# First expert layer, started inside the attention before it and ended inside the attention behind it, with its rows loaded six tiles ahead

## The diff under test

1. The gating is cut in two parts: 14 sequences (part 0) and 2 sequences (part 1). Part 0's transposes, logits, choice, slots and scaled rows are hooked into steps 15 and 16 of the rope attention; six of its scatters stand there on GpSimd ahead of the last norm. Part 1, the other 22 scatters of part 0 and the 4 of part 1 follow in the expert phase. Rows of part 1 that don't fit behind part 0's tiles go to further tiles, by some more operations in the chain.
2. The sorted rows are loaded into six buffers, up to six tiles ahead, in place of two.
3. The expert phase ends with the gathers of four sequences and the sums and norms of two. The other gathers (four sequences a step), sums and norms are hooked into steps -3 to 0 of the latent attention, which TensorE, VectorE and ScalarE enter when the last tile has its result and not when the last sequence is normed.
4. The scaled rows lie in the weight buffers of the second expert layer, whose weights are loaded behind the stores of the first one in place of at the start.

```diff
@@ -1058,12 +1060,18 @@
             for j in range(6):
                 if self.select and self.live(k):
                     causal(k, j)
+                if j == 0 and self.experts_first and k < 0:
+                    self.experts_first.pool_gathers(pool, k + 3)
                 if j == 0 and self.live(k - 1):
                     residual_rows(k - 1)
                 if j == 3 and self.kind == "latent" and self.live(k + 3):
                     latent_rows(k + 3)
                 if j == 4 and self.live(k - 1):
+                    if self.experts_after and k == self.last:
+                        self.experts_after.pool_early(pool, 0, 6)
                     norm(k - 1)
+            if self.experts_first and k < 0:
+                self.experts_first.pool_feed(pool, k + 3)
 
 
...
@@ -1310,6 +1320,8 @@
                         projections(k + 3)
                     if self.live(k + 1):
                         maxima(k + 1)
+                if self.experts_after and k >= B - 1:
+                    self.experts_after.pe_early(pe, j if k == B - 1 else 6 + j)
 
...
@@ -1411,6 +1423,12 @@
                         o_copy(k, 0)
                     if self.live(k + 3):
                         (latent_T_copy if latent else x_copy)(k + 3)
+                if self.experts_after and (k, j) == (B - 1, 5):
+                    self.experts_after.act_exponentials(act, 0)
+                if self.experts_first and j == 5 and -3 <= k <= 0:
+                    self.experts_first.act_feed(act, k + 4)
+                if self.experts_after and k == B:
+                    self.experts_after.act_early(act, j)
 
 
...
@@ -1552,6 +1570,12 @@
                         add_max(k + 1)
                     if self.live(k + 3):
                         products(k + 3, 0)
+                if self.experts_after and k >= B - 1:
+                    self.experts_after.dve_early(dve, j if k == B - 1 else 6 + j)
+                if self.experts_first and (k, j) == (self.first, 0):
+                    self.experts_first.dve_feed(dve, 0)
+                if self.experts_first and j == 3 and k < 0:
+                    self.experts_first.dve_feed(dve, k + 4)
 
 
...
     SLOTS = 256
+    ROWS_AHEAD = 6
...
+        self.xT = [c.rot[:].rearrange("p j l -> p (j l)"), c.xin[:].rearrange("p a t d -> p (a t d)")]
+        self.before = self.ready = self.cleared = None
+
+    def columns(self, part):
+
+        return (0, EARLY * T) if part == 0 else (EARLY * T, B * T)
+
+    def z(self, n):
+
+        return self.w["z"][n // (T * B // 2)][:, n // T % (B // 2), n % T, :]
+
+
+    def scatter(self, pool, first, last):
+        s, w = self.s, self.w
+        for n in range(first, last):
+            pool.wait_ge(s["za"], n + 1)
+            pool.indirect_dma_start(self.rows, bass.IndirectOffsetOnAxis(w["sli"][:, n:n + 1], 0), self.z(n), None)\
+                .then_inc(s["scat"], 16)
+
+    def pool_early(self, pool, first, last):
+        pool.wait_ge(self.cleared, 16)
+        pool.wait_ge(self.s["gate"], self.SLOT[0])
+        self.scatter(pool, first, last)
...
-                pool.wait_ge(s["zd"], q - w["z_act"] + 1)
-            pool.indirect_dma_start(self.rows, bass.IndirectOffsetOnAxis(w["sli"][:, n:n + 1], 0), w["z"][:, q, t, :],
-                                    None).then_inc(s["scat"], 16)
+        self.scatter(pool, 6, EARLY * T)
+        pool.wait_ge(s["gate"], self.SLOT[1])
+        self.scatter(pool, EARLY * T, B * T)
         pool.wait_ge(s["gate"], self.TILES)
         for j in range(self.NT):
             fetch(j)
         pool.wait_ge(s["out0"], 16 * ((self.NT + 1) // 2))
         pool.wait_ge(s["out1"], 16 * (self.NT // 2))
-
...
-            gather(q)
-        for g in range(4):
-            for q in range(4 * g + 4, min(4 * g + 8, B)):
-                gather(q)
-            scales(g)
+            self.gather(pool, q)
+        self.scales(pool, 0)
+        self.scales(pool, 1)
+
+    def gather(self, pool, q):
+        s, w, e = self.s, self.w, self.e
+        if q >= 4:
+            pool.wait_ge(e["res"].sem, e["res"].at(q - 4))
+        for t in range(T):
+            pool.indirect_dma_start(w["yt"][:, q % 4, t, :], None, self.made,
+                                    bass.IndirectOffsetOnAxis(w["sli"][:, 2 * q + t:2 * q + t + 1], 0))\
+                .then_inc(s[f"got{q % 4}"], 16)
+
+    def scales(self, pool, g):
+        w, e = self.w, self.e
+        first, last = self.FED[g]
+        at, count = slice(T * first, T * last), last - first
+        n = T * count
+        pool.wait_ge(e["mv"].sem, e["mv"].at(last - 1))
+        pool.tensor_tensor(w["ves"][:, at], w["mvs"][:, at, 1], w["epss"][:, 0:n], ALU.add).then_inc(e["ve"].sem, count)
+        pool.tensor_tensor(w["minus"][:, at], w["zeros"][:, 0:n], w["mvs"][:, at, 0], ALU.subtract).then_inc(e["ve"].sem, count)
+        pool.wait_ge(e["ve"].sem, e["ve"].at(last - 1))
+        pool.tensor_tensor(w["rstds"][:, at], w["ves"][:, at], w["halves"][:, 0:n], ALU.pow).then_inc(e["rstd"].sem, count)
+        pool.wait_ge(e["rstd"].sem, e["rstd"].at(last - 1))
+        pool.tensor_tensor(w["nmr"][:, at], w["minus"][:, at], w["rstds"][:, at], ALU.mult).then_inc(e["nmr"].sem, count)
...
+    def pool_gathers(self, pool, step):
+
+        for q in range(4 * step + 4, 4 * step + 8):
+            self.gather(pool, q)
+        self.scales(pool, step + 2)
+
+    def pool_feed(self, pool, step):
+        if step == 2:
+            self.scales(pool, 5)
+
...
         def load(j):
-            if j >= 2:
-                sp.wait_ge(s["tx_ps"], j - 1)
-            sp.dma_start(self.c.xin[:, j % 2], self.rows[j * self.SLOTS:(j + 1) * self.SLOTS].rearrange("(t p) d -> p t d", t=T))\
-              .then_inc(s[f"in{j % 2}"], 16)
+            if j >= self.ROWS_AHEAD:
+                sp.wait_ge(s["tx_ps"], j - self.ROWS_AHEAD + 1)
+            sp.dma_start(w["rows"][:, j % self.ROWS_AHEAD].rearrange("p (t d) -> p t d", t=T),
+                         self.rows[j * self.SLOTS:(j + 1) * self.SLOTS].rearrange("(t p) d -> p t d", t=T))\
...
-            if j >= 2:
-                store(j - 2)
-        store(self.NT - 2)
-        store(self.NT - 1)
+            store(j)
+            if j + self.ROWS_AHEAD < self.NT:
+                load(j + self.ROWS_AHEAD)
+
+
...
+    def pair_transposes(self, pe, p):
+        c, s = self.c, self.s
+        if p < EARLY // 2:
+            x, rmax = self.before.e["x"], self.before.e["rmax"]
+            pe.wait_ge(x.sem, x.at(2 * p + 1))
+            pe.wait_ge(rmax.sem, rmax.at(B - 1))
+            bank = c.S[:, 0, 0]
+            if p > 0:
+                pe.wait_ge(s["xt"], p)
+        else:
+            bank = c.S[:, 1, 0]
+        for n in range(2 * T):
+            mm = pe.transpose(bank[:, n * P:(n + 1) * P], c.X[:, 2 * p + n // T, n % T, :], c.ident[:])
+        mm.then_inc(s["xt_ps"], 1)
+
+    def pair_logits(self, pe, p):
+        c, s, w = self.c, self.s, self.w
+        pe.wait_ge(s["xt"], p + 1)
+        if p == EARLY // 2:
+            pe.wait_ge(s["gate"], 1)
+        for i in range(2 * T):
+            n = 2 * T * p + i
+            mm = pe.matmul(c.S[:, 0, 1, n * NE:(n + 1) * NE], self.xT[p % 2][:, i * P:(i + 1) * P], w["gate"][:],
+                           start=True, stop=True)
+        mm.then_inc(s["lg"], 1)
+
+    def ranks(self, pe, part):
+        c, s, w = self.c, self.s, self.w
+        first, last = self.columns(part)
+        bank, chosen = c.S[:, part, part], w["ohb"][:, first * NE:last * NE]
+        width = (last - first) * NE
+        pe.wait_ge(s["gate"], self.CHOSEN[part])
+        pe.matmul(bank[:, 0:width], w["earlier"][:], chosen, start=True, stop=True)
+        pe.matmul(bank[:, L:L + width], w["ones_b"][:], chosen, start=True, stop=True).then_inc(s["rank_ps"], 1)
+
+    def pe_early(self, pe, j):
+
+        if j == 0:
+            pe.wait_ge(self.ready[0], self.ready[1])
+        first, last = ((0, 1), (1, 3), (3, 5), (5, 7))[j] if j < 4 else (0, 0)
+        for p in range(first, last):
+            self.pair_transposes(pe, p)
+            if p > 0:
+                self.pair_logits(pe, p - 1)
+        if j == 4:
+            self.pair_logits(pe, EARLY // 2 - 1)
+        if j == 7:
+            self.ranks(pe, 0)
...
-            pe.wait_ge(s[f"in{j % 2}"], 16 * (j // 2 + 1))
+            pe.wait_ge(s[f"in{j % self.ROWS_AHEAD}"], 16 * (j // self.ROWS_AHEAD + 1))
             if j >= 2:
                 pe.wait_ge(s["hi"], j - 1)
                 pe.wait_ge(s["lo"], j - 1)
             for t in range(T):
-                mm = pe.transpose(c.A[:, j % 2, t * P:(t + 1) * P], c.xin[:, j % 2, t, :], c.ident[:])
+                mm = pe.transpose(c.A[:, j % 2, t * P:(t + 1) * P], w["rows"][:, j % self.ROWS_AHEAD, t * P:(t + 1) * P],
+                                  c.ident[:])
             mm.then_inc(s["tx_ps"], 1)
 
...
+    def act_exponentials(self, act, part):
+        first, last = self.columns(part)
```

(199 more changed lines are left out.)

132 lines of the change are left out of this document (72 added, 60 removed).

## The program it belongs to

```python
x = L0_attn_x                                                  # (16, 256, 128)
x = _layernorm(x + _L0_attn_ref(x, ...))                       # rope attention, 16 heads, causal
x = _layernorm(x + _L0_ffn_ref(x, ...))                        # the expert layer of this study
x = _layernorm(x + _L1_attn_ref(x, ...))                       # latent attention, 16 heads, causal
...
def _L0_ffn_ref(x, gate_w, gate_b, w1, b1, w2, b2):            # E = 8, K = 2, hidden 512
    logits = jnp.einsum('bsd,de->bse', x, gate_w) + gate_b
    scores = jax.nn.softmax(logits, axis=-1)
    topk_s, topk_i = jax.lax.top_k(scores, K)
    onehot = jax.nn.one_hot(topk_i, n_exp, dtype=scores.dtype)
    dispatch = jnp.einsum('bske,bsk->bse', onehot, topk_s)
    xf = x.reshape(-1, Dx)
    wf = dispatch.reshape(-1, n_exp)
    out = jnp.zeros_like(xf)
    for i in range(n_exp):
        wi = wf[:, i:i + 1]
        h = jax.nn.relu(xf * wi @ w1[i] + b1[i])
        y = h @ w2[i] + b2[i]
        out = jnp.where(wi > 0, y, out)
    return out.reshape(Bx, Sx, Dx)
```

## Where the time went without the edit

| what | value |
|---|---|
| measured time, median of 3 runs | 1667.51 us |
| lowest and highest of the 3 runs | 1659.62 and 1668.57 us |
| profiled execution, own time | 1659.61 us |
| span of the profiled execution | 1657.9 us |
| mean granted TensorE clock over the span | 0.894 |
| busy: TensorE matmul | 1321.1 us (80%) |
| busy: VectorE | 970.5 us (59%) |
| busy: ScalarE | 760.6 us (46%) |
| busy: GpSimd | 508.0 us (31%) |
| loads of the sorted rows, issue to landing (median of 23) | 2.3 us |

### One profiled run, no edit

One profiled execution on the slowest core, in us unless ns is written; L12 is line 12 of the kernel. 1 busy time (PEld: TensorE's weight loads), 2 busy tenths in 40 slices (PEclk: granted clock), 3 DMA queues, 4 the chain that ended last, 5 costly groups with the idle time before them and its releaser, 6 DMA issues.

```text
span 1657.9 us, 33249 instructions
## 1 busy us (share of the span) xinstructions
PE 1321.1 (80%) x12158; PEld 1045.0 (63%) x12158; DVE 970.5 (59%) x2600; ACT 760.6 (46%) x1355; POOL 508.0 (31%) x841
## 2 busy tenths in 40 slices
PE   4899999870366506899999854899996999998887
PEld 3666666560366404677777543566665999997677
DVE  4677777514244433678878558244444666665856
ACT  1465565521123122556665533476764555554332
POOL 0244444424422371355555434011110110011433
PEclk8899999855699856899999978799997999999989
DMA  9200000000111110000000000000000000000001
GB/s 323 61 2 2 2 2 2 2 1 29 45 46 46 46 40 1 2 1 2 2 1 2 2 1 1 1 2 2 1 2 1 2 2 1 2 1 1 1 17 36
DMA packets 32689, 30.30 MB, mean 18 GB/s; under 512 B 4673, under 2 KB 29329, under 8 KB 31889
## 3 DMA queue, kind: packets, MB, share of 16 engines
q1 hardware_dynamic: 30480, 23.98, 4.7%
q0 software_dynamic: 2048, 4.20, 0.8%
HBM read 17.95 MB, written 10.22 MB: 17 GB/s over the span
## 4 chain that ended last, share of the span: by engine, by line
PE 64%; DVE 11%; issue 8%; POOL 7%; ACT 4%; DMA 4%; SPq 1%; POOLq 0%; DVEq 0%; ACTq 0%
PE O L2198 7%; PE S L1168 6%; PE A L1122 4%; PE O L1232 4%; DMA xin<-moe_rows 3%; PE O L2613 3%; PE S L369 2%; PE S L2180 2%; PE O L439 2%; PE A L1144 2%; POOL rstd L176 2%; PE A L1145 2%; PE S L2182 2%; PE S L2181 2%; PE S L1158 2%
## 5 line engine op out<-in xcount | busy, mean ns | idle before, releaser
L1371 ACT ACTIVATE probs<-S 128x1024 f32<-128x1024 f32 x192 | 197.0, 1026 | 143.4 <-PE S L1168 143.2
L1035 POOL TENSOR_SCALAR_AFFINE_SELECT probs<-probs 128x512 f32<-128x512 f32 (+1 forms) x192 | 151.3, 788 | 354.6 <-ACT probs L1371 354.6
L1475 DVE TENSOR_REDUCE nm<-S 128x4 f32<-128x1024 f32 x128 | 156.3, 1221 | 66.0 <-PE S L1168 64.7
L172 POOL TENSOR_TENSOR ve<-mv,eps 128x2 f32<-128x2 f32 x112 | 22.0, 197 | 553.2 <-DVE mv L164 553.2
L2266 ACT ACTIVATE probs<-S,eb 128x256 f32<-128x256 f32 x256 | 107.7, 473 | 119.1 <-PE S L2182 119.1
L2198 PE MATMUL O<-ew,probs 128*128 128x128 f32 x1024 | 138.6, 279 | 0.3 <-ACT probs L2266 0.2
L2198 PEld LDWEIGHTS O<-ew,probs 128*128 128x128 f32 x1024 | 125.8, 192 | 5.2 <-ACT probs L2266 3.6
L1168 PE MATMUL S<-KS,QS 32*128 32x256 f32 (+1 forms) x1024 | 109.7, 313 | 0.0
L1168 PEld LDWEIGHTS S<-KS,QS 32*128 32x128 f32 x1024 | 73.5, 189 | 57.0 <-issue 57.0
L1168 PE MATMUL S<-QM,KS 32*128 32x256 f32 (+1 forms) x1024 | 103.3, 300 | 3.0 <-ACT probs L1371 1.5
L2413 DVE SCALAR_TENSOR_TENSOR probs<-O,sc,probs 128x128 f32<-128x128 f32 x224 | 68.4, 346 | 63.6 <-PE O L2198 59.3
(11 more groups left out here) (366 smaller groups left out, 3382.0 us busy)
## 6 DMA issues: line engine op xcount, KB each, us to landing
ew<-in_w SPq DMA_DIRECT2D x2, 2048.0 KB
moe_rows<-zeros SPq DMA_DIRECT2D x1, 2944.0 KB, 12.9
xin<-moe_rows SPq DMA_DIRECT2D x23, 128.0 KB, 2.3
ew<-in_w SPq DMA_DIRECT2D x2, 1024.0 KB
out<-X SPq DMA_DIRECT2D x16, 128.0 KB, 1.8
moe_made<-ctx_sb SPq DMA_DIRECT2D x12, 128.0 KB, 1.8
moe_made<-ctxT SPq DMA_DIRECT2D x11, 128.0 KB, 1.8
probs<-in_spread SPq DMA_DIRECT2D x1, 1024.0 KB, 5.2
```

What stands on the lines that cost most here:

```text
L1035: pool.affine_select(block, block, [[0, heads], [1, P]], ALU.is_ge, 0.0, base=0, channel_multiplier=-1)\
L1371: act.activation(c.probs[:, n].rearrange("p b g l -> p b (g l)"), c.S[:, 1], ACT.Exp, scale=self.scale)\
L1475: dve.tensor_reduce(c.nm[:, 1, 2 * pr:2 * pr + 2, 2 * u:2 * u + 2], c.S[:, 0].rearrange("p b (g k) -> p b g k", g=2), AX.X, ALU.max, negat ...
```

## Measured

New time over old: 0.9422, so faster.

The changed kernel takes 1566.38 us (median of 4 runs, 1563.20 to 1570.94), the kernel before 1663.57 us in the same comparison (median of 4, 1655.91 to 1668.57). The ratio is 0.9422, with a 95% interval of 0.9371 to 0.9473: 5.8% faster, some 97 us. The predicted 1578 us was 12 us too high, and the range held the time. The profiled execution took 1563.2 us for a span of 1561.5 us.

The account below looks back on a forecast made before the run. No engine is full; scatters (44 us), tiles (133 us) and gathers (57 us) bound the kernel in turn. Savings of 32 + 33 + 27 - 2 = 90 us give 1578 us, range 1556 to 1608.

Parts of the forecast that it names:

- The step on the tiles: Expert tiles: loads six ahead leave the path, TensorE sets the pace, 4.3 us a tile, 99 us: 33 us saved.
- The step on the early gating: Scatters after the rope attention: six go early, 26 hide part 1's gating; first tile near 402, not 434.6: 32 us saved.
- two delays of the rope attention's end: End of rope attention: last context some 10 us later than 344.7, last norm about 13 us later, at 365.
- The step on the gathers: Last tile into latent attention: first latent norm 28 us behind the tile, not 63; 35 saved, 8 given back.
- The term of 2 us for the late load of the second expert layer's weights: At the first gathers: the late weight load crosses them and costs 2 us.
- The rival: Both attentions in lockstep on TensorE, VectorE, ScalarE, tiles still 5.8 us: 1680 us; chance of slower 0.01.

Follow-up runs that it names:

- a run at the same clock of 0.50: The changed kernel with three row buffers in place of six, nothing else changed: 1620.73 us, ratio 0.9711 to the kernel before.
- three kernels: The changed kernel with three row buffers (1620.73 us); with two, loads ahead of unrelated stores (1567.37 us); with all gathers, sums and norms ahead of the latent attention (1609.34 us).

## Afterwards

### Why the prediction held, and where two of its terms were off

**The main cause of the 97 us.** It is the pace of the expert tiles: 5.8 us each before, 3.6 after (132.9 and 83.4 us for 23), 49.5 us in all, half of the gain. The rest is the earlier first tile, 21.3 us, and the overlap of the gathers with the latent attention, 28.1 us. Loads and stores share one queue that is served in program order. Before the change the load of a tile stood behind the store of the tile three before it, so it went out when that result was finished, 0.4 us behind the store and 2.3 us ahead of its own use. TensorE waited for it 1.8 us a tile. Two runs settle this. With three row buffers behind the same order of the queue, the tiles took 134.0 us and the kernel 48 us more than the change (1620.7 us). With two buffers, as before the change, but each load issued ahead of the unrelated stores, they took 83.4 us and the kernel 1567.4 us, as with six. The number of buffers was not the limit; the place in the queue was. Six ahead removes the wait because the store that a load then stands behind is that of the tile six before it.

**The step on the tiles: right way, size too small.** The prediction said that a tile would fall to 4.3 us and save 33 us. Measured were 3.6 a tile on average and 49.5 us. It took TensorE's busy time of 94.0 us in the kernel before as a floor and added to it. But the waits had lengthened that busy time; without them the same 690 matmuls were busy 81.6 us. So of the 49.5 us, 37.1 are idle time that went (38.9 to 1.9 us), and 12.4 are busy time that shrank with it.

The tiles one by one show two parts of these 12.4 us. The larger, about 8 us by an estimate from the tiles, is the clock. Of the tiles from the fourth to the twenty-second before the change, four had a mean granted clock of about 0.75 and TensorE busy 5.3 us, the other fifteen the full clock and 3.7 us; the second tile had 0.50 and 3.4 us for 2.2 after the change. In one of the four the clock was still full through the wait of 1.8 us and fell 0.4 us behind its end, while TensorE was busy again. After the change all tiles from the third on had the full clock. The smaller part, some 4.5 us, is not the clock: at full clock a tile was busy 3.66 us with the wait in it and 3.44 without. Probably each stop leaves the end of a matmul uncovered, since their rows are 0.28 us long and start 0.12 us apart. The Trainium skill describes such a coupling in "TensorE: Matmul & The Clock Gate", section "HAM oscillation — how this bites in real kernels": waits for DMA cost a second time when they let the clock fall. This case's traces agree in kind: the mean granted clock of the tiles was 0.91 and 0.90 in the two kernels with the waits and 0.97 in the two without. The waits in that section's example are 3 to 5 us long and the clock falls at every one; here they were 1.8 us and it fell behind four of nineteen. Which four, stays open.

**The step on the early gating: right way, size too large.** The prediction had the first tile at 402 us, 32 us earlier; it was at 413.3, 21.3 us earlier. It named two delays of the rope attention's end, the gating chain ahead of the last context and the six scatters ahead of the last norm. In the trace the first is 10.0 us (context ready at 355.9, begun at 365.9) and the second 3.8 (statistics ready at 370.5, norm begun at 374.3), as forecast. It left out a third: TensorE's own transposes and logits of 14 sequences, which stretch step 15. The context's inputs were ready at 355.9 in place of 344.7, 11.2 us late. That is the missing 11 us, since the first tile starts a fixed time behind the end of that TensorE work, most of it 18 us of dependent VectorE operations and 32 scatters of 1.26 us each: 65.3 to 65.6 us in all five kernels with the early gating. TensorE was busy 22.0 of 22.5 us there, at a granted clock of 0.65 against 0.76 in that step before the change, so part of the 11 us may be the clock's. With each pair's logits done twice, the stretch grew to 38.9 us, all of it busy, from 27.0 in a run at the same clock of 0.50. So it is work, not waiting for copies. The kernel took 8 us more than the change, which agrees but is not clear of noise by itself.

**The early start is still worth having.** With the gating of the 14 sequences put back behind the rope attention the kernel took 14 us more (1581.5 us). The rope attention ended 23 us earlier there (353.7 us in place of 377.0), and the kernel lost that and more to gating with nothing beside it. A later end of one layer was the price of an earlier start of the next.

**The step on the gathers: right.** The prediction had the first latent norm 28 us behind the last tile, 35 us less than before, and 8 us given back in the first latent steps. The trace has 27.6 us (63.2 before), and from that norm to the projections of sequence 3 62.9 us in place of 55.4, 7.5 given back. With the gathers put back ahead of the latent attention the kernel took 39 us more (1609.3 us), and its trace 36 us more from the last tile's result to the projections of sequence 3. Of the 8 us beyond 28, 3.2 lie ahead of the first latent norm, where GpSimd was busy 3.0 us longer than before the change, mostly with smaller groups of norms. The other 4.8 fall in the first latent steps at a lower granted clock (0.65 against 0.75 before the change). The term of 2 us for the late load of the second expert layer's weights was not tested: every run kept that load, and the 28.1 us net contain whatever it costs.

**The sum.** 32 + 33 + 27 - 2 = 90 us was predicted; 21.3 + 49.5 + 28.1 - 2.5 = 96.4 us was found between the two spans, where the last term stands behind the parts that the prediction priced. (By its own figures the tiles would save 34 us, 132.9 less 23 times 4.3.) One term was 11 us too large and another 16 too small, so the good total owes something to luck; of the 12 us to the measured time, another 4 come from the base, 1667.5 us in the prediction and 1663.6 in the comparison. The rival had both attentions run in lockstep, 35 us more at each end, and the tiles stay at 5.8 us. The lockstep did not come about: the rope attention's last norm ended 25 us later (11 of it TensorE's own work, 14 the two delays forecast), and 7.5 us were given back in the first latent steps. The tiles at 5.8 us were close by: three buffers behind the same queue order were enough for them, though the kernel was still at 1620.7 us.

### What to carry to other kernels

When an engine waits about the same time for each load, look at the queue's own rows before adding buffers. A load issued a fraction of a microsecond behind a store is held by what that store waits for. Ask which tile the store belongs to: three tiles back it cost 1.8 us a tile here, six tiles back, at the same 0.4 us, nothing. Moving the load ahead of the store frees it as well, with two buffers. When waits go away, expect TensorE's busy time to shrink with them if some tiles ran below full clock, and take the floor from the tiles at full clock (3.7 us here) and not from the mean (4.1). Work hooked into another layer's steps has to be costed on every engine it touches, also on the one whose share of it looks small.

### What the runs showed of the hardware

TensorE can be busy without a break and still be granted half its clock. In three kernels the 27.0 us of transposes and 8-column products mixed with the rope attention's last scores were busy 100% at a granted clock of 0.50, that is 1.2 GHz, and so were the 38.9 us with the logits done twice. In the change's profiled execution the same work as in the three had a mean of 0.65 and took 22.5 us. In the kernel before, the same step without that work had this row, 0.76 at a busy time of 13.9 of 19.7 us:

```profile
325.00:344.70 19.70, 13.90 (x150) 8.73 (x146) 2.03 (x8) 8.05 (x10) 8.83 (x13) 0.76 0.00 1
```

Counted from the rope attention's last projections, the first tile came 4.4 to 6.0 us later in the three kernels than in the change; 4.5 us of it is this stretch. No run shows why the clock was higher in the one.

After waits of about 1.8 us TensorE's clock fell to a half in four of nineteen tiles and stayed full in fifteen. It was busy 5.3 us in each of the four and 3.7 us in each of the others.
